# A two-layer graph network: fetching x pairs in destination order instead of reordering finished edge rows

### What is the reference?

```python
h = jnp.maximum(_layernorm(x), 0.0)
# layer 0, 4 heads, two kinds of score (radial, tangential)
proj = jnp.einsum('nf,hfg->nhg', h, w_proj)
delta = proj[src] - proj[dst]
radial_logits = jnp.einsum('ehf,hf->eh', delta, radial_score) - radial_distance_scale * edge_weight[:, None]
tangential_logits = jnp.einsum('ehf,hf->eh', delta, tangential_score)
def seg_softmax_msg(logits):                      # over the edges of one dst
    m = segment_max(logits, dst); e = jnp.exp(logits - m[dst])
    alpha = e / segment_sum(e, dst)[dst]
    return segment_sum(alpha[:, :, None] * delta, dst)
out = (seg_softmax_msg(radial_logits) + seg_softmax_msg(tangential_logits)).mean(axis=1)
x = x + h + nan_to_num(out) @ w_out
# layer 1: three rounds of gated message passing over the same edges
h = jnp.maximum(_layernorm(x), 0.0)
x = x + layer1(h, src, dst)
```

### Which lines change?

The x rows of an edge are now fetched directly in destination order, after the sort. The destination ids are known from the sort. The source id and the weight of each slot are looked up: the edge id's high part is broadcast to all partitions, ScalarE turns it into a one-hot matrix, TensorE multiplies it with a table of source ids and weights split into bf16 parts, and VectorE picks the column. Scores and differences are written in place, so the rows in memory and their gather are gone. All 50 dense chunks of the first stretch are beside the pairs through five buffers instead of two; the other 48 are now beside weighing, where weighing (and so the products behind it) is issued one chunk ahead of the dense work. The softmax runs on 128 partitions of 1638 elements. All 196 destination lookups follow the fetches. The diff is cut to its core.

```diff
-DEEP = 24
+DEEP = 12
+LEAD = 8
+FARS = 3
-RUN_IDS = [[*range(DA), DCH, DCH + 1], [*range(49)], [*range(49, DCH + 2)]]
+RUN_IDS = [[*range(NCH)], [*range(NCH, DCH + 2)], [*range(49)], [*range(49, DCH + 2)]]
-HC = 8
-KC = T // HC
+HC = 16
+KC = 13
 SCAN = KC * TE
...
+        def look_sp(sp, e):
+            if e < NCH:
+                if e >= 2:
+                    sp.wait_ge(signal("look_hot"), e - 1)
+                sp.dma_start(EIDS[e % 2], rowe_d[:, C * P * e:C * P * (e + 1)].broadcast_to([P, C * P])).then_inc(signal(f"q_in{e % 2}"), 16)
+
+        def look_act(s_, e):
...
+                for h in range(2):
+                    s_.activation(SQH[b][h], EIDS[b], ACT.Square, bias=hotb[:, h:h + 1])
+                s_.drain()
+                for h in range(2):
+                    ins = s_.activation(GE[b][h], SQH[b][h], ACT.Relu, bias=hotb[:, 2:3], scale=-1.0)
+                ins.then_inc(signal("look_hot"), 1)
+
+        def look_pe(pe, e):
...
+                for k in range(C):
+                    o_ = bank[4 + 2 * b + k // 2][:, (k % 2) * 2 * COLS:(k % 2 + 1) * 2 * COLS]
+                    for h in range(2):
+                        for part in range(2):
+                            pe.matmul(o_, GE[b][h][:, k * P:(k + 1) * P], LT[:, h, part, :], start=(h + part == 0), stop=False)
+                        ins = pe.matmul(o_[:, COLS:], GE[b][h][:, k * P:(k + 1) * P], LT[:, h, 2, COLS:], start=False, stop=(h == 1))
+                ins.then_inc(signal("look_mm"), 1)
+
+        def look_dve(v, e):
...
+                for k in range(C):
+                    t = C * e + k
+                    v.scalar_tensor_tensor(PICK0[k], steps[:, 0:COLS], col_e[:, t:t + 1], row(k, 0), ALU.is_equal, ALU.mult, accum_out=SRCF[:, at_ + k:at_ + k + 1])
+                v.drain()
+                v.tensor_copy(far0[:, C * e:C * e + C], SRCF[:, at_:at_ + C]).then_inc(signal("far0_ready"), 1)
+                for k in range(C):
+                    t = C * e + k
+                    ins = v.scalar_tensor_tensor(PICK0[C + k], steps[:, 0:COLS], col_e[:, t:t + 1], row(k, 1), ALU.is_equal, ALU.mult, accum_out=wz[:, t, 0:1])
+                ins.then_inc(signal("look_sel"), 1)
...
             for c in range(NCH):
-                b, r = c % 2, c % ROWB
-                v.wait_ge(signal(f"ring{c % RING}"), pair_need(c))
+                b = c % 2
+                v.wait_ge(signal(f"ring{c % RING}"), own_need(c))
+                v.wait_ge(signal(f"pair{c % FARS}"), far_need(c))
                 rows = GR[:, c % DEEP]
-                norm_dve(v, "g", c, b, LOOP_A, dBuf, rows.rearrange("p c d f -> p (c d) f"))
+                norm_dve(v, "g", c, b, RUN_A, rows.rearrange("p c d f -> p (c d) f"))
...
-                if c >= ROWB:
-                    v.wait_ge(signal(f"e_out{r}"), 16 * (c // ROWB))
-                v.tensor_tensor(ROW[:, r, :, F + H8:], rows[:, :, 0, :], XC[:, b, :, 0, :], ALU.add).then_inc(signal("g_own"), 1)
-                dense_second(v, LOOP_A, c, b, P, dBuf)
+                v.tensor_tensor(big2[:, tiles(c), :], rows[:, :, 0, :], XC[:, b, :, 0, :], ALU.add).then_inc(signal("g_own"), 1)
+                look_dve(v, c + AHEAD)
+                dense_second(v, RUN_A, c, b, P, run_buf(RUN_A, c))
...
-            run_dve(v, RUN_A)
-            run_stored(v, RUN_A)
...
-            pipelined(v, [(0, weigh)])
+            v.wait_ge(signal("g_copy"), NCH)
+            weigh(0, 0, 0)
+            for c in range(NCH):
+                if c + 1 < NCH:
+                    weigh(c + 1, (c + 1) % 2, (c + 1) // 2)
+                if c < len(RUN_W[2]):
+                    run_step(v, RUN_W, c)
+            run_stored(v, RUN_W)
...
-            pipelined(s_, [(0, out_t), (1, out_v), (2, lambda c, b, j: ends_act(s_, "m", c, b, j))])
+            for c in range(NCH + 2):
+                if c < NCH:
+                    out_t(c, c % 2, c // 2)
+                if c < len(RUN_W[2]):
+                    run_act_step(s_, RUN_W, c)
+                if 0 <= c - 1 < NCH:
+                    out_v(c - 1, (c - 1) % 2, (c - 1) // 2)
+                if 0 <= c - 2:
+                    ends_act(s_, "m", c - 2, c % 2, (c - 2) // 2)
...
+            def fetch_own(c):
...
+                for k in range(C):
+                    g.indirect_dma_start(GR[:, c % DEEP, k, 0, :], None, a["x"], bass.IndirectOffsetOnAxis(ap=own0[:, c * C + k:c * C + k + 1], axis=0),
+                                         bounds_check=top, oob_is_err=False).then_inc(landed, 16)
+
+            def fetch_far(c):
+                landed = signal(f"pair{c % FARS}")
+                g.wait_ge(signal("far0_ready"), c + 1)
...
+                for k in range(C):
+                    g.indirect_dma_start(GR[:, c % DEEP, k, 1, :], None, a["x"], bass.IndirectOffsetOnAxis(ap=far0[:, c * C + k:c * C + k + 1], axis=0),
+                                         bounds_check=top, oob_is_err=False).then_inc(landed, 16)
+
             g.wait_ge(signal("indices_ready"), 1)
+            staged(NCH, [(0, fetch_own), (LEAD, fetch_far)])
...
-            for q in range(NG):
-                landed = signal(f"ring{q % RING}")
-                if q >= RING:
-                    g.wait_ge(landed, rows_need(q - RING))
-                for t in range(q * GRP, (q + 1) * GRP):
-                    g.indirect_dma_start(big[:, t, :], None, e_d, bass.IndirectOffsetOnAxis(ap=perm0[:, t:t + 1], axis=0),
-                                         bounds_check=top, oob_is_err=False).then_inc(landed, 16)
```

More of the change, by code:

```diff
@@ L30 @@
 RING = 5
-DEEP = 24
+DEEP = 12
+LEAD = 8
+FARS = 3
 ROWF = 2 * F + H8
[L33 to L39, removed]
+AHEAD = 4
+PAIRS_IN = 16 * T // RING
+ROWS_IN = PAIRS_IN
 SORT = 32768
@@ L42 @@
 HALF = N // 2
+COLS = 98
 OFFSET = 1 << 23
@@ L55 @@
 HUGE = 3.4028234663852886e38
-HC = 8
-KC = T // HC
+HC = 16
+KC = 13
+TS16 = HC * KC
 SCAN = KC * TE
@@ L176, in build @@
         Gf = G[:, :, :, :, :].rearrange("p b c d f -> p (b c d f)")
-        by_e = [Gf[:, k * T:(k + 1) * T].bitcast(I32) for k in range(2)]
+        own0, far0 = [Gf[:, k * T:(k + 1) * T].bitcast(I32) for k in range(2)]
         wz = Gf[:, 2 * T:4 * T].rearrange("p (t r) -> p t r", r=2)
-        perm0 = Gf[:, 4 * T:5 * T].bitcast(I32)
-        w_e = b2[:, 8300:8300 + T]
-        GR = regs[:, 0:DEEP * 8 * F].rearrange("p (r c d f) -> p r c d f", c=C, d=2, f=F)
-        ROW = b2[:, 6000:6000 + ROWB * C * ROWF].rearrange("p (b c f) -> p b c f", b=ROWB, f=ROWF)
+        col_e = Gf[:, 4 * T:5 * T]
+        w_e = b2[:, 8300:8300 + SW]
+        wr = b2[:, 10600:10600 + SW]
+        DSTC = b2[:, 10000:10000 + 2 * SW]
+        EHR = b2[0:HT, 4500:4628].bitcast(BF16).rearrange("r (q j) -> r q j", j=128)
+        PAY = b2[:, 4700:4700 + T].bitcast(I32)
+        GR = regs[:, 0:DEEP * 8 * F].rearrange("p (r c d f) -> p r c d f", c=C, d=2, f=F)
+        GE = [[regs[:, 6600 + (2 * k + h) * 256:6856 + (2 * k + h) * 256].bitcast(BF16) for h in range(2)] for k in range(2)]
+        EIDS = [regs[:, 7624 + k * 256:7880 + k * 256].bitcast(BF16) for k in range(2)]
+        SQH = [[regs[:, 8136 + (2 * k + h) * 256:8392 + (2 * k + h) * 256].bitcast(BF16) for h in range(2)] for k in range(2)]
+        LT = regs[:, 9160:9160 + 588].bitcast(BF16).rearrange("p (h k j) -> p h k j", h=2, k=3)
+        PICK0 = [regs[:, 9760 + k * COLS:9760 + (k + 1) * COLS] for k in range(2 * C)]
+        SRCF = late[:, 2 * T:2 * T + 4 * C]
+        hotb = sb("hotb", [P, 4])
         SE = late[:, 0:2 * T].rearrange("p (t k) -> p t k", k=2)
@@ L185, in build @@
         ZTs = [SQ[:, :, :, :, :].rearrange("p b c d f -> p (b c d f)"), den[:, 1024:2048]]
-        LGP = regs[:, 9480:9480 + T * H8]
-        BT = den[:, 3200:4000].rearrange("p (t h) -> p t h", h=HEADS)
+        LGP = regs[:, 9480:9480 + TS16 * H8]
+        BT = den[:, 3200:3200 + TS16 * HEADS].rearrange("p (t h) -> p t h", h=HEADS)
         NB = [regs[:, k * 512:(k + 1) * 512].rearrange("p (t e) -> p t e", e=P) for k in range(4)]
         EB = regs[:, DEEP * 8 * F:DEEP * 8 * F + 2 * T]
+        wX = [regs[:, 2048 + k * 512:2560 + k * 512].rearrange("p (r f) -> p r f", f=F) for k in range(DEPTH)]
+        wC = [regs[:, 4608 + k * 512:5120 + k * 512].rearrange("p (r f) -> p r f", f=F) for k in range(2)]
+        wQ = [regs[:, 11776 + k * 512:12288 + k * 512].rearrange("p (r f) -> p r f", f=F) for k in range(2)]
         STg = [den[:, 2048 + k * 512:2560 + k * 512].rearrange("p (t e) -> p t e", e=P) for k in range(2)]
[L191 to L196, removed]
+        IDS = den[:, 0:SCAN + 2]
+        SQn = den[:, 0:SCAN]
+        SAME = regs[:, 0:SCAN + 1]
+        NEG = regs[:, 3160:3160 + SCAN + 1]
+        SL = regs[:, 6320:6320 + SCAN]
+        SP_ = regs[:, 9480:9480 + SCAN]
         ccol = sb("ccol", [P, 8])
-        crow = den[0:1, 4000:4400]
-        carr = den[0:1, 4400:4800]
-        FLS = den[0:F, 4000:4400].rearrange("f (t k) -> f t k", k=2)
+        crow = den[0:1, 1700:2340]
+        carr = den[0:1, 2400:3168]
```

(188 more changed lines are left out.)

183 lines of the change are left out of this document (76 added, 107 removed).

### Where does the old version spend its time?

How to read it: one execution, slowest core, us unless ns; L and a number is a source line. 1 busy time by engine, 2 the same in 40 slices (tenths; PEclk the granted TensorE clock), 3 DMA queues, 4 the chain that set the end, 5 groups by cost and what they waited for, 6 DMA issues and landing times.

```text
span 3316.2 us, 30932 instructions
## 1 busy us (share of the span) xinstructions
PE 1482.3 (45%) x7796; PEld 1161.2 (35%) x7796; DVE 2175.3 (66%) x5257; ACT 742.6 (22%) x1801; POOL 2154.5 (65%) x2044
## 2 busy tenths in 40 slices
PE   1121111100002986653666444665666655665664
PEld 0011111100002985552555333443444444444442
DVE  7777777788367334434666433797866988866875
ACT  0022222222001540001222333112443113441000
POOL 6777777377788877776666776005774007773776
PEclk9999999999976985556777666897787997886655
DMA  1134433256400002214222111233332333332443
GB/s 30 30 86 111 110 103 104 87 175 181 108 16 15 0 14 69 71 53 96 68 67 61 37 38 34 55 81 90 94 101 75 78 84 90 101 104 75 125 118 86
DMA packets 288530, 258.83 MB, mean 78 GB/s; under 512 B 162153, under 2 KB 202781, under 8 KB 288256
## 3 DMA queue, kind: packets, MB, share of 16 engines
q1 hardware_dynamic: 225152, 203.25, 22.0%
q0 software_dynamic: 63232, 53.99, 7.9%
HBM read 171.16 MB, written 97.71 MB: 81 GB/s over the span
## 4 chain that ended last, share of the span: by engine, by line
POOL 39%; DVE 20%; issue 16%; PE 11%; DMA 9%; DVEq 3%; ACT 1%; SPq 1%; POOLq 0%; ACTq 0%
POOL big L919 13%; DMA den<-in_x 8%; POOL big L1754 6%; POOL out L926 6%; POOL G L910 5%; DVE den L1193 5%; POOL x_after_layer L580 5%; POOL regs L1726 4%; PE bank L839 3%; DVE big L1207 2%; DVE XC L488 2%; PE bank L832 2%; DVE regs L1073 1%; DVE den L365 1%; DVE dstat L363 1%
## 5 line engine op out<-in xcount | busy, mean ns | idle before, releaser
L919 POOL DMA_INDIRECT big<-layer_rows,late x392 | 425.9, 1086 | 318.5 <-SPq L991 199.6
L1726 POOL DMA_INDIRECT regs<-in_x,G x400 | 421.9, 1055 | 133.1 <-issue 121.6
L1738 POOL DMA_INDIRECT farf<-dst_float,VAL x196 | 291.2, 1485 | 65.0 <-issue 62.7
L1363 PE MATMUL bank<-regs,SQ 99*128 99x256 bf16 x1764 | 275.0, 319 | 77.8 <-DVE SQ L1186 77.8
L1754 POOL DMA_INDIRECT big<-edge_rows,G x200 | 207.6, 1038 | 111.9 <-issue 60.3
L910 POOL DMA_INDIRECT G<-x_after_layer,own_i x196 | 200.5, 1023 | 104.5 <-issue 54.0
L926 POOL DMA_INDIRECT out<-G,scat_i x196 | 196.1, 1000 | 107.9 <-issue 62.6
L1193 DVE SCALAR_TENSOR_TENSOR den<-steps,late,bank 128x256 f32<-128x256 f32 x588 | 246.8, 475 | 8.1 <-PE bank L1363 8.1
L580 POOL DMA_INDIRECT x_after_layer<-G,idx_s x200 | 196.8, 984 | 68.8 <-issue 62.3
L1363 PEld LDWEIGHTS bank<-regs,SQ 99*128 99x128 bf16 x1764 | 188.7, 113 | 142.0 <-DVE SQ L1186 96.9
L910 POOL DMA_INDIRECT G<-x_after_layer,far_i x196 | 195.6, 998 | 62.5 <-issue 62.5
(11 more groups left out here) (376 smaller groups left out, 4671.9 us busy)
## 6 DMA issues: line engine op xcount, KB each, us to landing
den<-in_x SPq DMA_DIRECT2D x96, 256.0 KB, 5.2
x_after_layer<-den SPq DMA_DIRECT2D x96, 256.0 KB, 3.3
regs<-x_after_layer SPq DMA_DIRECT2D x96, 256.0 KB, 3.1
out<-regs SPq DMA_DIRECT2D x96, 256.0 KB, 2.1
XC<-row_of_far_degree SPq DMA_DIRECT2D x147, 128.0 KB, 3.6
edge_rows<-big SPq DMA_DIRECT2D x50, 265.6 KB
regs<-tile_nodes SPq DMA_DIRECT2D x50, 256.0 KB, 3.3
layer_rows<-TS SPq DMA_DIRECT2D x98, 128.0 KB, 2.0
```

Of the source, the lines that this page charges most:

```text
L919: ahead(g, l, REVERSED, lambda u, l=l: g.indirect_dma_start(far[:, tile_of(u // C, u % C), :], None, xt_d[l - 1], bass.IndirectOffsetOnAxi ...
L1363: ins = pe.matmul(bank[2 + 2 * b + k // 2][:, (k % 2) * 256:(k % 2) * 256 + 256], OH[b][0:RB1 + 1, k * P:(k + 1) * P], TAB[0:RB1 + 1, part ...
L1726: g.indirect_dma_start(GR[:, c % DEEP, k, d, :], None, a["x"], bass.IndirectOffsetOnAxis(ap=by_e[d][:, c * C + k:c * C + k + 1], axis=0), ...
L1738: g.indirect_dma_start(farf[:, u:u + 1], None, dstf_d, bass.IndirectOffsetOnAxis(ap=perm_i[1][:, u:u + 1], axis=0), bounds_check=top, oob_ ...
```

### How fast was the old version?

| what | value |
|---|---|
| median of 3 (lowest, highest) | 3319.06 us (3314.2, 3319.73) |
| profiled execution, its span | 3318.0 us, 3316.2 us |
| busy: VectorE, GpSimd, TensorE, ScalarE | 2175.3, 2154.5, 1482.3, 742.6 us |
| GpSimd, destination lookups (L1738), 196 | 291.2 us busy, 1485 ns each |
| GpSimd, edge gather (L1754), 200 | 207.6 us busy, 1038 ns each |
| VectorE, one pass over a dense chunk (L363, L365, L370, L377, L380) | 679 to 693 ns each, and a reciprocal (L375) of 200 ns |
| VectorE, weighing one chunk (L713) | 1226 ns |
| VectorE, selection over 256 columns (L1193) | 475 ns |

### What was predicted before the run?

Until 1240 us a row of stages bounds the kernel: pair loop to 740 at GpSimd's pace, alpha near 825, weighing and carry to 1135, 105 us before the old 1240, scatter as before: 3212 us, range 3160 to 3262.

### Faster or slower?

The edit saved 1.7% of the run time.

The kernel after takes 3260.38 us (median of 8, 3253.99 to 3268.33) against 3318.2 us: a ratio of 0.9828, 95% interval 0.9816 to 0.984. It is faster by 57.8 us, inside the range of 3160 to 3262 but at its slow edge; 3212 had been forecast.

What follows compares the result with a forecast made beforehand.

Steps and rivals of the forecast that it cites:

- The gather is gone: Before softmax: deleting the trip through memory (659 to 938, 279 us) lets fetches, 1.36 us each, start near 176 and set the pace.
- The loop ends with the fetches: Pair loop: GpSimd's 8 fetches per chunk (10.9 us) set the pace, so the loop ends near 740, 196 us before the old gather.
- Weighing at 5.6 us per chunk: Weighing beside 48 dense chunks: 5.6 us per chunk with half-clock stretches, 280 us, to about 1117, and 1135 with the carry.
- its last sum: End of weighing's carry: 1135 against an old end of 1240, a gain of 105 us, with the scatter following as before.
- The rival ending, slower: Fetches slowed to 1.65 us (+110 us) and half clock through weighing (6.6 us per chunk, +50): about 3370 us, chance 0.05.

### Why was the prediction right in its direction and short of its size?

**The main cause.** Until alpha is ready the kernel gained 199 us (849.8 instead of 1048.4): the edge rows no longer go through memory and back, and the softmax takes 66.5 us on 128 partitions instead of 110.6 on 64. Weighing with its carry (the step that passes on the sums of nodes split between tiles) then takes 329.8 us instead of 186.7, because 48 dense chunks stand beside it and TensorE runs at a granted clock of 0.50 (1.2 GHz) instead of 1.00 (2.4 GHz). What is left is some 55 us of stage time and the measured 57.8 us of the program. With the dense arithmetic taken out of weighing, its transfers kept, the clock was 1.00 and the kernel took 3139.5 us. With those chunks done in full but by themselves ahead of the softmax it took 3322.69 us, no better than the 3318.49 before. So, measured against the kernel before, the whole gain is an overlap: fetching in destination order pays because the dense work that the old gather hid can be put beside weighing, and it costs there, in stage time, 143 us against the 205 it costs alone.

**The gather is gone: right.** The prediction let the fetches start after the sort, at 1.36 us each, with GpSimd and not VectorE setting the pace, and end near 740. They cost 1.36 to 1.38 us with their issue, from 178.9 us, and the last was issued at 736.3. VectorE waited 87.0 us in all for x pairs in this loop; GpSimd waited 10.1 us for VectorE's look-ups.

**The loop ends with the fetches: wrong by 26 us.** The prediction took the end of the fetches for the end of the loop. Each chunk needs four fetches for its destination end, issued eight chunks ahead, and four for its source end. The first kind was through at 677.0, so the last chunks needed only four fetches each (5.5 us) and VectorE, at 9.6 us per chunk and 7.4 in the last three, which had no look-ups beside them, was the slower. When the last fetch was issued it still had three chunks to begin; it began its last at 756.0 and finished the dense chunk beside it at 765.9, where 740 had been forecast. With 17.5 us from there to the scan ids and 66.5 for the softmax (20 and 65 had been forecast) alpha came 25 us later than the forecast 825.

**Weighing at 5.6 us per chunk: the mis-sized term.** The prediction expected a mix of full and half clock. There was no mix: after some 3 us at 1.00 at the start the clock stayed at 0.50 from 866 us to the end of the stage, TensorE was busy for 300 of the 305 us from 860 to 1165, and a chunk took 6.15 us. From alpha to the end of the carry that made 329.8 us instead of the forecast 310, another 20. The two terms are 45 us: the stage behind began at 1179.7 instead of 1135, and the forecast of 3212 was 48 us short. Most of the rest is a slip in its last sum, which took the gain off an old end of 1240 us where the carry had ended at 1235.1.

**Why the clock fell, as far as the runs show.** At full clock TensorE needs 3.3 us per chunk. VectorE, with a dense chunk between two weighings, delivers one every 4.7 to 4.9 us, and the third one later still: its first turn at the dense work begins two chunks and waits 1.7 us for ScalarE, so that 9.9 us lie between its second and third weighing (857.29 and 867.15 us). In the kernel after the clock rose to 1.00 at 862 us, behind the 16 transposes of the first two chunks. TensorE then waited 4.95 us for the third weighing, and the clock was at 0.50 when it went on. From there on TensorE was the limit: it never waited, took 6.15 us per chunk, and its clock never rose. With the dense arithmetic left out there was no such wait, the clock rose at 860 us and stayed.

With 14 added products per chunk the kernel took 3197.33 us instead of 3260.38. They did not prevent the fall: the same wait came (4.00 us), and the clock was at 0.50 behind it. They brought it back: it was at 1.00 again at 877 us, right behind the next 14, and stayed there for the rest of the stage, in which TensorE had no wait left. So a wait came before each fall, and the unchanged products of a chunk did not lift the clock in 300 us where the added ones did. Whether the late third weighing alone cost the stage its clock is not shown: waits of an estimated 1.5 us per chunk (4.8 less 3.3), which a TensorE at full clock would have met without added products, occur in no run.

The Trainium skill ("TensorE: Matmul & The Clock Gate", section "What's actually happening") says that the clock is throttled by default and that activity releases it. The trace agrees at the start of weighing, where the clock rose from 0.50 to 1.00 with the first two chunks. Behind the wait it shows no release: 100.00 of 100 us busy stood beside 0.50.

**The rival ending, slower: did not come.** It needed fetches slowed to 1.65 us by the busier VectorE and half clock through weighing. The second half of it came true; the fetches took 1.38 us at most on average, issue included, with VectorE busy for 69% to 82% of the time, and the 196 destination lookups behind them were issued by 1047.4, as forecast, so that GpSimd waited 137.6 us for the scatter's rows.

### What carries over to other kernels?

Before dense work is put beside a stage of products, compare the feeder's new time per chunk with TensorE's at full clock (here 4.9 against 3.3 us). If the feeder becomes the slower, reckon with TensorE at half clock for the whole stage, here 6.15 us per chunk, and not with a mean of the two; one wait at the start was all that the trace shows before it. If the stage then shows a TensorE without waits at half clock, added products are a cheap trial. A removed round trip is worth only what the work that it hid costs in its new place, so price that place first. When a loop's fetches end, look at how many chunks the slower engine still has before it.

### What was not expected of the hardware?

TensorE stayed at 0.50 for some 300 us while it was busy without a gap, in the same products that ran at 1.00 through the stage when the dense arithmetic was left out. Where the clock did rise in this stage, 16 transposes in a row (the first two chunks) or the 14 added products had just run or were ending; in the stage's steady order 8 transposes, 16 products of the projection and 8 small ones alternate. Which property of the added products lifts the clock, and whether fewer or only a few of them at the start would do, is open.

More work made it faster: 700 added products took 63 us off the kernel.

GpSimd's indirect DMAs can be held up by VectorE. In the kernel before, from 950 to 1000 us, a destination lookup took either 1.0 us or, begun while VectorE ran a long operation on two inputs, until 0.8 to 0.9 us behind the end of that operation: the one from 966.84 to 973.13 us stood beside a scan that ended at 972.32. Beside VectorE's reciprocal, which has one input, from 1025.1 to 1044.9 us, those begun took 1.0 us each. This was off the path before and after the change; with the dense arithmetic left out the lookups were on the path, and no run was made on it.
